# Half-chunk stores and reloads in the projection, two more places for the last weights, and ScalarE copies in the encoder

### What is the reference?

```python
# x (1024 x 2048), e = four rows gathered by ids (1024 x 4 x 4)
def enc(W1, b1, g, be, W2, b2):                       # twice: real and imaginary
    h = gelu(_ln(x @ W1.T + b1, g, be))
    return (h @ W2.T + b2).reshape(Bsz, N, D)         # N = 4 tokens, D = 512
# attention of 8 heads over the 4 tokens, complex magnitudes, softmax
out_r, out_i = (w @ v) per head
attn_r = out_r @ Wo_r.T + bo_r                        # the projection
attn_i = out_i @ Wo_i.T + bo_i
R = einsum('bnd,ned->bne', attn_r, int_Wr) - einsum('bnd,ned->bne', attn_i, int_Wi)
I = einsum('bnd,ned->bne', attn_r, int_Wi) + einsum('bnd,ned->bne', attn_i, int_Wr)
f = cos(phase between tokens i and j) * strength      # the interference
sup = sum over i, j of f * (R, I)[j];  normalised;  measured;  LayerNorm, gelu
y = relu(relu([out, x] @ W_top1 + b_top1) @ W_top2 + b_top2) @ W_top3
```

### What does the change do?

In the encoder both copies of an M2 product of the third and fourth matrix are ScalarE's, one behind the other per bank, and ScalarE does the squares of step s behind the splits of step s and ahead of the copies, where before it did those of step s + 1 behind both. In the first attention chunk four low splits come ahead of the first evacuation. In the projection each half is stored and reloaded by itself: the reload of half 1, the loads of interference weights, the store of half 0, the next reload of half 0, the store of half 1. VectorE splits both halves and then both weight tiles. Token 3's first two weight pieces are loaded to `stage[:, 1]` during the last projection chunk, the other two through `stage[:, 0]`'s two places.

```diff
@@ encoder, ScalarE
                     act.activation(c_buf[:, 1, t, :], acc[:, t, :], ACT.Identity, scale=1.0 if p == M6 else -1.0,
                                    bias=bias[:, at_bias:at_bias + 1]).then_inc(bank_free if p == M6 else act_free, 1)
+                    if p == M2:
+                        act.wait_ge(stored[0], 64 * m)
+                        if m < 3:
+                            act.wait_ge(summed, stat_count(m - 1, C12))
+                        act.activation(c_buf[:, 0, t, :], acc[:, t, :], ACT.Identity,
+                                       bias=bias[:, at_bias:at_bias + 1]).then_inc(bank_free, 1)
                     return
...
                 split_w(s)
                 split_x(s)
+                for tile in stats_at(s):
+                    square_tile(*tile)
                 if s == KH + 1:
...
-                for tile in stats_at(s + 1):
-                    square_tile(*tile)
                 if h_at(s - 1):
@@ encoder, VectorE
-                if p == M2 and m < 2:
+                if p == M2:
                     into(1, bank_free, freed(m, M6, t), bank_free, ALU.subtract)
-                elif p == M2:
-                    dve.wait_ge(stored[0], 64 * m)
-                    at_bias = KT * m + KH + t
-                    dve.tensor_scalar(c_buf[:, 0, t, :], acc[:, t, :], bias[:, at_bias:at_bias + 1], None,
-                                      ALU.add).then_inc(bank_free, 1)
...
-                    if ended != M6 or over >= 2:
+                    if ended != ORDER[over][0] and (ended != M2 or over < 2):
@@ attention, VectorE
+                if first(c):
+                    split_range(range(EARLY, EARLY + DK))
                 evacuate(c, 0)
                 if first(c):
-                    split_range(range(EARLY, 2 * EARLY))
+                    split_range(range(EARLY + DK, 2 * EARLY))
@@ projection, SyncE
+            def reload(c, r):
+                sp.wait_ge(split_done, place(c, r))
+                load_x(c + 1, r, stage[:, r, :, :], tile_in[r])
+
+            def chunk(c):
+                reload(c, 1)
+                load_int(c - 1)
+                store(c, 0)
+                if not isinstance(c, int):
+                    reload(c + 1, 0)
+                    store(c, 1)
...
-            store(0)
-            with sp.Fori(1, AHEAD + 1) as c:
-                load_int(c - 1)
-                for r in range(2):
-                    sp.wait_ge(split_done, START + 2 * (c - 1) + r + 1)
-                    load_x(c + 1, r, stage[:, r, :, :], tile_in[r])
-                store(c)
-            for c in range(AHEAD + 1, CHUNKS - 1):
-                for r in range(2):
-                    sp.wait_ge(split_done, place(c, r))
-                    load_x(c + 1, r, stage[:, r, :, :], tile_in[r])
-                store(c)
+            store(0, 0)
+            reload(1, 0)
+            store(0, 1)
+            with sp.Fori(1, AHEAD) as c:
+                chunk(c)
+            chunk(AHEAD)
             sp.wait_ge(split_done, place(CHUNKS - 1, 0))
             for r in range(2):
-                sp.wait_ge(stored[r], 16 * CHUNKS)
+                sp.wait_ge(stored[r], 16 * (CHUNKS - r))
...
-            store(CHUNKS - 1)
+            store(CHUNKS - 2, 1)
+            sp.wait_ge(split_done, place(CHUNKS - 1, 1))
+            for t in range(2):
+                sp.dma_start(stage[:, 1, 2 * t:2 * t + 2, :], io["w_int"][12 + t]).then_inc(last_in, 16)
             for r in range(2):
-                sp.wait_ge(stored[r], 16 * (CHUNKS + 1))
+                store(CHUNKS - 1, r)
@@ projection, VectorE
                 for r in range(2):
                     split_x(c, r)
-                    split_int(c - 1, r)
+                for i in range(2):
+                    split_int(c - 1, i)
@@ interference, SyncE
-            for t in range(W_LOADS):
-                if t < 2:
-                    sp.wait_ge(a_split, t + 1)
-                else:
-                    sp.wait_ge(w_split, t - 1)
+            for t in range(2, W_LOADS):
+                sp.wait_ge(a_split, t - 1)
                 sp.dma_start(stage[:, t % 2, :, :], io["w_int"][12 + t]).then_inc(tile_in[t % 2], 16)
+            for sem, count in projected.sems["stored"]:
+                sp.wait_ge(sem, count)
@@ interference, the raw weights of token 3 that ScalarE and VectorE split
+        def third_raw(t):
+            return w[:, 2 * t:2 * t + 2, :] if t < 2 else stage[:, t % 2, :, :]
```

More of the change, by code:

```diff
@@ L1200, in out_proj @@
         next_in = m.sem("next_in")
+        last_in = m.sem("last_in")
         hi_done = m.sem("hi_done")
@@ L1229, in load_x, with store @@
                                      src[c, blk, r * HD:(r + 1) * HD, odd::2, :]).then_inc(landed, 16)
-            def store(c):
-                for r in range(2):
-                    sp.wait_ge(free, 8 * c + 4 * r + 12)
-                    sp.dma_start(dst[c, r].rearrange("n p x -> p n x"),
-                                 out_st[:, r, :, :, :].rearrange("p n k b -> p n (k b)")).then_inc(stored[r], 16)
+            def store(c, r):
+                sp.wait_ge(free, 8 * c + 4 * r + 12)
+                sp.dma_start(dst[c, r].rearrange("n p x -> p n x"),
+                             out_st[:, r, :, :, :].rearrange("p n k b -> p n (k b)")).then_inc(stored[r], 16)
             def load_int(c):
@@ L1391, in out_proj @@
             "carried": (next_in, 64),
+            "last_weights": (last_in, 32),
             "weights": (int_split, 2 + 2 * AHEAD),
@@ L1628, in split_hi @@
             if not early:
-                act.wait_ge(tile_in[n % 2], 16 * (2 * c + n // 2 + W_LOADS // 2))
+                act.wait_ge(tile_in[n % 2], 16 * (2 * c + n // 2 + 1))
                 act.wait_ge(ready, NT * c + n - 1)
@@ L1689, in split_meas @@
             def split_meas(t):
-                act.wait_ge(tile_in[t % 2], 16 * ((TILES + W_LOADS) // 2 + t // 2))
+                act.wait_ge(tile_in[t % 2], 16 * (TILES // 2 + 1 + t // 2))
                 act.wait_ge(ready, TILES - 1)
@@ L1765, in on_scalar @@
             for t in range(W_LOADS):
-                act.wait_ge(tile_in[t % 2], 16 * (t // 2 + 1))
-                act.activation(w3_hi[:, t, :, :], stage[:, t % 2, :, :], ACT.Identity).then_inc(hi_done, 1)
+                if t < 2:
+                    act.wait_ge(*projected.sems["last_weights"])
+                else:
+                    act.wait_ge(tile_in[t % 2], 16)
+                act.activation(w3_hi[:, t, :, :], third_raw(t), ACT.Identity).then_inc(hi_done, 1)
             split_hi(act, 0, 2)
@@ L1947, in on_vector @@
                 dve.wait_ge(hi_done, t + 3)
-                dve.tensor_tensor(w3_lo[:, t, :, :], stage[:, t % 2, :, :], w3_hi[:, t, :, :].bitcast(F32),
+                dve.tensor_tensor(w3_lo[:, t, :, :], third_raw(t), w3_hi[:, t, :, :].bitcast(F32),
                                   ALU.subtract).then_inc(w_split, 1)
```

### What did one profiled run look like?

How to read it: one execution, slowest core, us unless ns; L and a number is a source line. 1 busy time by engine, 2 the same in 40 slices (tenths; PEclk the granted TensorE clock), 3 DMA queues, 4 the chain that set the end, 5 groups by cost and what they waited for, 6 DMA issues and landing times.

```text
span 2729.2 us, 36243 instructions
## 1 busy us (share of the span) xinstructions
PE 2648.7 (97%) x13648; PEld 2171.1 (80%) x13648; DVE 1957.5 (72%) x2539; ACT 1185.9 (43%) x1620; POOL 242.9 (9%) x363
## 2 busy tenths in 40 slices
PE   8999999998999999999999999999998999999897
PEld 6887888887788888887888888888777888888675
DVE  6687978889988888886654555555332798999643
ACT  3453355434653355434434433344343445445453
POOL 3160001011000111101000000000000111110000
PEclk9999999999999999999999999999999999999999
DMA  9667656376546867665311122223775334434310
GB/s 361 217 211 261 247 193 227 128 270 228 172 163 234 293 215 268 240 238 185 109 40 31 54 61 61 61 77 89 219 225 198 108 124 139 134 120 139 107 56 31
DMA packets 193942, 445.84 MB, mean 163 GB/s; under 512 B 18834, under 2 KB 82338, under 8 KB 193572
## 3 DMA queue, kind: packets, MB, share of 16 engines
q1 hardware_dynamic: 157860, 321.53, 35.6%
q0 software_dynamic: 35968, 122.79, 13.2%
HBM read 345.16 MB, written 99.09 MB: 163 GB/s over the span
## 4 chain that ended last, share of the span: by engine, by line
PE 70%; DVE 16%; issue 6%; ACT 4%; DMA 4%; DVEq 0%; SPq 0%; POOL 0%; ACTq 0%; POOLq 0%
PE enc_acc L653 13%; PE enc_acc L655 12%; PE enc_acc L654 12%; PE att_ps L1096 4%; PE att_ps L1097 4%; PE att_ps L1098 4%; PE att_ps L1110 2%; PE att_ps L1111 2%; PE att_ps L1112 2%; DVE int_dot L1837 2%; DVE enc_c_buf L529 2%; PE out_ps L1357 2%; PE out_ps L1359 1%; PE out_ps L1358 1%; PE att_ps L1145 1%
## 5 line engine op out<-in xcount | busy, mean ns | idle before, releaser
L653 PE MATMUL enc_acc<-enc_x_hi,enc_w_hi 128*128 128x512 f32 x1792 | 703.4, 393 | 28.5 <-DVE enc_x_lo L521 15.9
L654 PE MATMUL enc_acc<-enc_x_lo,enc_w_hi 128*128 128x512 f32 x1792 | 700.6, 391 | 0.0
L655 PE MATMUL enc_acc<-enc_x_hi,enc_w_lo 128*128 128x512 f32 x1792 | 700.2, 391 | 0.0
L653 PEld LDWEIGHTS enc_acc<-enc_x_hi,enc_w_hi 128*128 128x128 f32 x1792 | 338.2, 189 | 107.6 <-DVE enc_w_lo L514 17.1
L655 PEld LDWEIGHTS enc_acc<-enc_x_hi,enc_w_lo 128*128 128x128 f32 x1792 | 338.4, 189 | 70.9
L654 PEld LDWEIGHTS enc_acc<-enc_x_lo,enc_w_hi 128*128 128x128 f32 x1792 | 338.4, 189 | 69.9 <-issue 0.5
L406 ACT ACTIVATE enc_w_hi<-keep_carry 128x1024 fp32r<-128x1024 f32 x149 | 158.1, 1061 | 344.4 <-DVE keep_carry L497 257.3
L514 DVE TENSOR_TENSOR enc_w_lo<-keep_carry,enc_w_hi 128x1024 fp32r<-128x1024 f32 x149 | 182.0, 1221 | 87.8 <-ACT enc_w_hi L406 87.4
L1096 PE MATMUL att_ps<-att_s_parts,att_w_hi 128*128 128x512 f32 x512 | 202.1, 395 | 2.5 <-DVE att_w_lo L957 1.9
L1097 PE MATMUL att_ps<-att_s_parts,att_w_hi 128*128 128x512 f32 x512 | 199.4, 389 | 0.0
L1098 PE MATMUL att_ps<-att_s_parts,att_w_lo 128*128 128x512 f32 x512 | 199.3, 389 | 0.0
(11 more groups left out here) (255 smaller groups left out, 4850.9 us busy)
## 6 DMA issues: line engine op xcount, KB each, us to landing
keep_carry<-w_enc SPq DMA_DIRECT2D x256, 512.0 KB, 4.6
enc_w_more<-w_enc SPq DMA_DIRECT2D x128, 512.0 KB, 4.5
pre<-enc_c_buf POOLq DMA_DIRECT2D x24, 1024.0 KB, 5.8
enc_raw<-pre POOLq DMA_DIRECT2D x64, 256.0 KB, 6.2
mixed<-late_tiles SPq DMA_DIRECT2D x32, 512.0 KB, 3.1
attn<-out_out_st SPq DMA_DIRECT2D x16, 1024.0 KB, 5.0
keep_carry<-attn SPq DMA_DIRECT2D x32, 512.0 KB, 3.8
int_top<-top_x POOLq DMA_DIRECT2D x31, 512.0 KB, 4.7
```

Source lines behind the costliest of these rows:

```text
L653: pe.matmul(acc[:, t, :], w_hi[:, s % RING, rows], x_hi[:, s % RING, :], start=k == 0, stop=False)
L654: pe.matmul(acc[:, t, :], w_hi[:, s % RING, rows], x_lo[:, s % RING, :], start=False, stop=False)
L655: last = pe.matmul(acc[:, t, :], w_lo[:, s % RING, rows], x_hi[:, s % RING, :], start=False, stop=k == KH - 1)
```

### How long did it take before?

| what | value |
|---|---|
| median of 3 runs | 2728.52 us |
| profiled execution, its own time / span | 2731.02 us / 2729.2 us |
| TensorE (PE) busy | 2648.7 us, 97% |
| VectorE (DVE) busy | 1957.5 us, 72% |
| ScalarE (ACT) busy | 1185.9 us, 43% |
| encoder and what overlaps it, 55 to 1540 us | PE 1463.82 of 1485 us |
| projection, 1900 to 2060 us | PE 151.59, DVE 56.05, ACT 62.27 of 160 us |
| change to the interference, 2060 to 2100 us | PE 34.64 of 40 us |
| interference, 2100 to 2560 us | PE 451.96, DVE 405.40, ACT 218.73 of 460 us |
| head, 2560 to 2729 us | PE 143.95 of 169 us |

### What was predicted before the run?

The prediction took TensorE to bound the kernel, busy 2648.7 of 2729.2 us, so only its idle time could be won. Terms of 7 + 4 - 1 + 2 + 2 = 14 us led from 2728.5 to 2714 us, range 2706 to 2723 us.

### Did it help?

New time over old: 0.9976, so close to no change.

The changed kernel takes 2725.16 us (median of 11 runs, 2721.53 to 2727.58), against 2730.65 us for the kernel before in the same comparison: a ratio of 0.9976, with a 95% interval of 0.9968 to 0.9983. It is faster by 5.5 us by the medians and 6.6 us by the ratio, a small gain, clear of the noise. The forecast was 2714 us, a gain of 14 us, with a range of 2706 to 2723 us, so the time lies outside the range.

A forecast was written before the change was run, and what follows sets the result against it.

The forecast's parts named there:

- 7 us off for the projection: Projection: splitting both inputs first and issuing reloads half a chunk apart was to remove waits for input low parts, 7 us.
- the issues stay the same in number and so fit a chunk: Projection: issues and stores, unchanged in number, were to fit within a chunk; support for the 7 us gain.
- the five waits: Projection: TensorE's waits for input low parts, 7.6 us, blamed on input splits standing behind a late-loaded interference weight tile.
- the copies on ScalarE: Encoder's third matrix, end of M2: moving VectorE's copies to ScalarE was to win 4 us of a 5.3 us wait.
- 1 us was to be paid in the fourth: Encoder's fourth matrix: the slower pace of freeing banks might cost 1 us, where no such wait existed.
- the squares behind the splits: Input-split waits: with VectorE's relief, the squares' new place was to take about 2 of 4.5 us.
- 2 us from the early weights of token 3: Interference: earlier weights were to let VectorE begin sooner and perhaps cut 2 us of the 4.1 us measurement-weight wait.
- The strongest case for a slower kernel: Copies delay weight splits in both matrices, reloads meet stores; some 10 us of waits each place, 2733 us; slower: chance 0.04.

### Why was the prediction wrong?

**The main cause: the reordered DMA issues closed a loop longer than a chunk's matmuls.** The prediction took 7 us off for the projection, and argued that the issues stay the same in number and so fit a chunk. That is the step that failed: their number stayed the same, but their order decides what waits for what. In the changed kernel SyncE issues, in this order, the reload of half 0, a store, the reload of half 1 and then the loads of interference weights. VectorE splits these weights ahead of the next chunk's half 0, and the next reload of half 0 waits for the split of that half. So 24.5 to 25.7 us of issues (12.0 us of the 24.5 for the two reloads alone), a DMA and splits follow one another in each chunk where TensorE needs 21.75 us. TensorE's waits for input low parts in the projection rose from 7.6 to 12.1 us, and the stage, from its first to its last high-times-high matmul, from 185.3 to 190.2 us. With nothing changed but the weight loads moved ahead of the reload of half 1, the stage took 173.5 us and the kernel 2708.96 us, where the changed kernel takes 2725.16 us. With the encoder and attention edits alone it took 2717.43 us, so the edits of the projection and the interference together cost 6 to 8 us.

The page "DMA: Bandwidth & Descriptors" of the Trainium skill says (section "Anatomy of one DMA — SWDGE (gpsimd) path") that DMA engines do not wait on semaphores, and that any such wait happens on the issuing sequencer before dispatch. This case agrees: SyncE waited 51.2 us for input low parts between 1900 and 2050 us, and the weight loads behind these waits were held up with them. "TensorE: Matmul & The Clock Gate" of the Trainium skill (row "Engine queue depth") has the queues of ScalarE and VectorE as strictly first in, first out. That agrees too. VectorE waited 88.4 us for weight tiles in the projection, 14.7 us of them up to 1945.81 us. The input split behind that wait began only at 1949.72 us, though the high part that it needs had been ready since 1938.24 + 1.91 = 1940.15 us.

**Right: what the old waits were.** The prediction said that the five waits were there because an input split stood behind a weight tile whose load had not landed. With VectorE's new order alone on the old kernel these waits are gone and the kernel takes 2719.31 us in place of 2729.73 us. The term was even too small: 10 us by the time, and 11.8 us in the stage, for the 7 us taken off. A wait of 0.8 us for an evacuation went as well, and behind the longest wait, of 2.5 us, eight matmuls had come 0.43 us apart in place of 0.23 us. The gain was there to be had; the new order of the issues took it back.

**About right: the copies on ScalarE.** With both copies of an M2 bank on ScalarE, 4 us were to go at the end of M2 in the encoder's third matrix, and 1 us was to be paid in the fourth. The single wait of 5.3 us became seven with 2.0 us in total, and the fourth matrix has no new one. With the copies but without the new place of the squares the encoder ended 2.1 us earlier than before, or 2.9 us counted from 612 us on, a point ahead of the third matrix.

**Mis-sized: the squares behind the splits.** About 2 us were taken off for VectorE's relief and the squares together. With the squares alone put back the encoder ended 7.4 us later, 6.0 us of it behind the 612 us mark, and the kernel took 2728.95 us in place of 2725.16 us. The prediction read the waits for input splits (4.5 us) and missed their cause: a square waited for VectorE in ScalarE's queue, ahead of the next weight split, and stretched VectorE's round from 6.61 to 7.78 us. VectorE fell back by another 1.17 us in each of four such rounds, which the prediction had seen only as its late copies at the end of M2.

**Missed: the attention's first chunk.** No term was given to the four low splits that now come ahead of the first evacuation in attention. With them waits of 1.9 and 0.4 us are gone, and one of 1.2 us fell to 0.4 us; the stretch from the last encoder matmul to the first projection matmul is 2.9 us shorter.

**Wrong: 2 us from the early weights of token 3.** The interference was to start sooner and shorten TensorE's wait for the measurement weights by 2 us. ScalarE's first reading of an interference product does come earlier, 15.6 us behind the stage's first matmul for 23.0 us. But the stretch from the first to the last high-times-high matmul of that stage is 445.6 us for 445.3 us, and the wait for measurement weights is still 4.1 us. No run tested this edit by itself; as it stands, the earlier start won nothing.

In sum the terms forecast were 7 + 4 - 1 + 2 + 2 = 14 us; the traces show -4.9 (projection) + 9.5 (encoder) + 2.9 (attention) - 0.4 (the rest) = 7.1 us. The strongest case for a slower kernel had named new waits in the projection, but put them down to reloads meeting stores at the memory. With the weight loads moved, 238 GB/s went through where the changed kernel had 215 GB/s, and the waits were gone: the cause was the order of the issues.

### What carries over to other kernels?

When an edit reorders issues or splits, don't count what an engine does per round; follow one semaphore round through every in-order queue until it comes back to itself, and compare that sum with the bound engine's time for a round. A small helper operation (a square, a weight split) that waits for another engine belongs behind the operations that the next step needs, in every queue that holds both. Two edits of one stage should be timed apart: VectorE's new order alone was worth 10 us here, and together with the new order of the issues the stage became 4.9 us longer than before. The best order of issues that was tried made the stage 173.5 us long, and so did VectorE's new order with the old issues.

### What did the runs show of the hardware?

A short wait of TensorE can cost more than itself. TensorE's timeline in the changed kernel, behind the wait of 3.65 us in the projection:

```profile
1952.15 0.79 PE L1370 MATMUL out_ps<-out_x_hi,out_w_hi 128*128 128x512 f32 x1 [3.65 <-DVE out_x_lo L1338]
1952.73 0.63 PE L1371 MATMUL out_ps<-out_x_lo,out_w_hi 128*128 128x512 f32 x1
...
1954.44 0.63 PE L1372 MATMUL out_ps<-out_x_hi,out_w_lo 128*128 128x512 f32 x1
...
1955.39 0.39 PE L1372 MATMUL out_ps<-out_x_hi,out_w_lo 128*128 128x512 f32 x1
```

Six matmuls start 0.43 us apart, the lower clock level of 1.2 GHz, before they return to 0.23 us at 2.4 GHz; the granted clock from 1950 to 1955 us is 0.66. Not every wait has such a stretch behind it. In the changed kernel two of the six have one (those of 3.65 and 3.51 us), in the kernel before one of the five for input low parts (that of 2.48 us), and in the kernel with the squares put back a wait of 3.64 us has none:

```profile
2009.03 0.49 PE L1370 MATMUL out_ps<-out_x_hi,out_w_hi 128*128 128x512 f32 x1 [3.64 <-DVE out_x_lo L1338]
2009.36 0.39 PE L1371 MATMUL out_ps<-out_x_lo,out_w_hi 128*128 128x512 f32 x1
2009.59 0.40 PE L1372 MATMUL out_ps<-out_x_hi,out_w_lo 128*128 128x512 f32 x1
```

So the length of a wait alone does not tell whether slow matmuls follow. Over the stage the changed kernel needs 190.2 - 173.5 = 16.7 us more than the kernel without waits, of which 12.1 us are waits; before it was 11.8 us for 8.4 us of waits. On average a microsecond of waiting cost about 1.4 us here. By the starts of the matmuls, the slow stretches make up about 3 us of the 4.6 us beyond the waits in the changed kernel. Most of the rest is the profile's way of counting: a wait is counted from the end of the matmul ahead of it, 0.39 us behind its start, where the next matmul can start after 0.23 us.
